# Output splines shared between ScalarE and VectorE, difference planes, and a new order of cross attention and tail

## The diff under test

Three of the four fold-and-clip parts of the output splines are computed by VectorE (`dve_clip`), with clips of the opposite sign; one stays on ScalarE. The basis itself is written as a plane (k+4), and only the plane below the middle (k) is masked; GpSimd subtracts the weights of k+4 from those of k, since B·1(x<m)·(w_k - w_k+4) + B·w_k+4 is the same sum. The squares go to two PSUM banks and no longer to SBUF. The orders of ScalarE, PE and VectorE in cross attention and behind it are rewritten; `widen` of both tiles comes ahead of both `down` products, and there are fewer idle matmuls there.

```diff
+DIFFERENCE_STEPS = [4, 5, 0, 1, NB, 6, 7, 2, 3]
...
+                self.by_dve = by_dve
+                self.fold_step, self.clipped_by_dve = ([[sem(f"{name}_{n}{t}{i}") if (t, i) in by_dve else None for i in range(2)] for t in range(NT)]
+                                                       for n in ("fold_step", "clipped_by_dve"))
                 self.masked = event(name + "_masked", NB)
-                self.order = STEPS
+                self.differences = differences
+                self.order = DIFFERENCE_STEPS if differences else STEPS
...
             def act_square(self, act, t, i):
-                await_(act, self.clipped, t, 2 * (i * self.groups // 2 + 1))
+                if (t, i) in self.by_dve:
+                    act.wait_ge(self.clipped_by_dve[t][i], 2)
+                else:
+                    n = i * self.groups // 2
+                    await_(act, self.clipped, t, 2 * (n + 1 - self.others(t, n)))
...
+            def dve_clip(self, dve, t, i):
+
+                at = self.part(i)
+                u, far, near = (buf[t][:, at] for buf in (self.u, self.far, self.near))
+                step = self.fold_step[t][i]
+                dve.wait_ge(*self.ready_in(t))
+                for k in range(4)[at]:
+                    nc.vector.tensor_scalar(self.u[t][:, k], self.source(t), 1.0 / H_GRID, 1.5 - k, ALU.mult, ALU.add).then_inc(step, 1)
+                dve.wait_ge(step, 2)
+                nc.vector.scalar_tensor_tensor(out=u, in0=u, scalar=-1.0, in1=u, op0=ALU.mult, op1=ALU.max).then_inc(step, 1)
+                dve.wait_ge(step, 3)
+                nc.vector.tensor_scalar(u, u, 2.0, None, ALU.subtract).then_inc(step, 1)
+                dve.wait_ge(step, 4)
+                nc.vector.scalar_tensor_tensor(out=u, in0=u, scalar=-1.0, in1=u, op0=ALU.mult, op1=ALU.max).then_inc(step, 1)
+                dve.wait_ge(step, 5)
+                nc.vector.tensor_scalar(near, u, 1.0, 0.0, ALU.subtract, ALU.min).then_inc(self.clipped_by_dve[t][i], 1)
+                nc.vector.tensor_scalar(far, u, 2.0, 0.0, ALU.subtract, ALU.min).then_inc(self.clipped_by_dve[t][i], 1)
...
             def dve_basis(self, dve, t, i):
                 far = self.far[t][:, self.part(i)]
                 basis, cube = self.squares(t, i)
+                wide, narrow = (cube, far) if (t, i) in self.by_dve else (far, cube)
                 await_(dve, self.cubed, t, 2 * i + 2)
-                nc.vector.tensor_tensor(basis, far, cube, ALU.subtract).then_inc(self.basis.sem, 1)
+                if self.differences:
+                    nc.vector.tensor_tensor(self.planes[t][:, 4 + 2 * i:6 + 2 * i], wide, narrow, ALU.subtract).then_inc(self.masked.sem, 2)
+                else:
+                    nc.vector.tensor_tensor(basis, wide, narrow, ALU.subtract).then_inc(self.basis.sem, 1)
 
             def dve_planes(self, dve, t, i):
                 basis, _ = self.squares(t, i)
-                await_(dve, self.basis, t, i + 1)
+                if self.differences:
+                    await_(dve, self.masked, t, 4 * i + 2)
+                else:
+                    await_(dve, self.basis, t, i + 1)
                 for n, k in enumerate(range(4)[self.part(i)]):
+                    if self.differences:
+                        nc.vector.scalar_tensor_tensor(out=self.planes[t][:, k], in0=self.source(t), scalar=H_GRID * (k - 1.5),
+                                                       in1=self.planes[t][:, k + 4], op0=ALU.is_lt, op1=ALU.mult).then_inc(self.masked.sem, 1)
+                        continue
...
-        out_kan = Splines("out_kan", lambda t: cross.o_feat[:, t], lambda t: (cross.flipped_out.sem, t + 1), 2, in_planes(x_kan.planes),
-                          temps=(ctx_kan.u, ctx_kan.far, ctx_kan.near), planes=ctx_kan.planes)
+        out_kan = Splines("out_kan", lambda t: cross.o_feat[:, t], lambda t: (cross.flipped_out.sem, t + 1), 2, beside(banks[5], banks[1]),
+                          temps=(ctx_kan.u, ctx_kan.far, ctx_kan.near), planes=ctx_kan.planes, by_dve=((0, 0), (0, 1), (1, 1)),
+                          differences=True)
...
+                pool.wait_ge(out_w_ready, NB + 1)
+                nc.gpsimd.tensor_tensor(kan_wo[:, 0:NB // 2].rearrange("p c o -> p (c o)"), kan_wo[:, 0:NB // 2].rearrange("p c o -> p (c o)"),
+                                        kan_wo[:, NB // 2:NB].rearrange("p c o -> p (c o)"), ALU.subtract).then_inc(out_w_ready, 1)
...
                 q_copies(0)
-                for u in range(4):
+                for u in range(5):
                     cross.act_exp(act, u)
                 cross.act_out(act, 2)
-                cross.act_exp(act, 4)
+                cross.act_exp(act, 5)
                 cross.act_out(act, 3)
-                cross.act_exp(act, 5)
+                cross.act_exp(act, 6)
                 v_to_sbuf()
-                for u in range(6, 8):
-                    cross.act_exp(act, u)
+                cross.act_exp(act, 7)
+                cross.act_exp(act, 8)
                 cross.act_out(act, 6)
-                cross.act_exp(act, 8)
+                cross.act_exp(act, 9)
                 cross.act_values(act, 0, 0)
                 cross.act_out(act, 7)
-                for u in range(9, 12):
+                for u in range(10, 12):
                     cross.act_exp(act, u)
                 cross.act_values(act, 0, 1)
                 cross.act_exp(act, 12)
@@ -855,26 +897,21 @@
                 cross.act_exp(act, 14)
                 cross.act_flip_out(act, 0)
                 cross.act_exp(act, 15)
-                out_kan.act_fold(act, 0, 0)
-                out_kan.act_distance(act, 0, 0)
                 cross.act_out(act, 14)
-                out_kan.act_clip(act, 0, 0)
-                cross.act_values(act, 1, 0)
-                out_kan.act_square(act, 0, 0)
-                cross.act_values(act, 1, 1)
-                out_kan.act_fold(act, 0, 1)
-                out_kan.act_distance(act, 0, 1)
-                out_kan.act_clip(act, 0, 1)
+                out_kan.act_tanh(act, 0)
+                act.wait_ge(cross.e_done, cross.heads_upto(len(cross.units)))
+                for i in range(2):
+                    out_kan.act_square(act, 0, i)
+                    cross.act_values(act, 1, i)
                 cross.act_flip_out(act, 1)
-                out_kan.act_square(act, 0, 1)
-                out_kan.act_tanh(act, 0)
-                for n in range(2):
-                    out_kan.act_fold(act, 1, n)
-                    out_kan.act_distance(act, 1, n)
-                    out_kan.act_clip(act, 1, n)
-                    out_kan.act_square(act, 1, n)
-                    if n == 0:
-                        out_kan.act_tanh(act, 1)
+                out_kan.act_fold(act, 1, 0)
+                out_kan.act_distance(act, 1, 0)
+                out_kan.act_clip(act, 1, 0)
+                act.wait_ge(out_kan.masked.sem, 2)
+                out_kan.act_square(act, 1, 0)
+                out_kan.act_tanh(act, 1)
+                act.wait_ge(out_kan.masked.sem, NB - 2)
+                out_kan.act_square(act, 1, 1)
                 bring_silu()
                 for t in range(NT):
                     norm3.act(act, t)
...
-                        c = STEPS[i]
+                        c = out_kan.order[i]
...
                 cross.pe_scores(pe, 0, 1, 2, 3)
+                rotate(1, 0)
                 kan_values(x_kan, 0, 0, range(0, 6))
-                rotate(1, 0)
+                cross.pe_turn(pe, 0)
                 kan_values(x_kan, 0, 0, range(6, 9))
                 await_(pe, roped, NT - 1)
-                cross.pe_turn(pe, 0)
-                kan_values(x_kan, 0, 1, range(0, 3))
                 cross.pe_turn(pe, 1)
                 cross.pe_scores(pe, 4, 5, 6, 7)
-                kan_values(x_kan, 0, 1, range(3, 9))
-                for u in range(2, 6):
-                    cross.pe_turn(pe, u)
+                cross.pe_turn(pe, 2)
+                cross.pe_turn(pe, 3)
+                kan_values(x_kan, 0, 1, range(0, 5))
+                cross.pe_turn(pe, 4)
+                kan_values(x_kan, 0, 1, range(5, 9))
+                cross.pe_turn(pe, 5)
                 cross.pe_scores(pe, 8, 9, 10, 11)
                 cross.pe_values(pe, 0, 0)
                 cross.pe_turn(pe, 6)
@@ -1065,37 +1104,30 @@
                 cross.pe_turn_out(pe, 0)
                 cross.pe_turn(pe, 10)
                 cross.pe_turn(pe, 11)
-                cross.pe_turn(pe, 12)
                 cross.pe_flip(pe, 0)
-                cross.pe_turn(pe, 13)
-                cross.pe_turn(pe, 14)
-                cross.pe_values(pe, 1, 0)
-                cross.pe_values(pe, 1, 1)
-                cross.pe_turn(pe, 15)
-                cross.pe_values(pe, 1, 2)
-                cross.pe_values(pe, 1, 3)
+                for u in range(12, 16):
+                    cross.pe_turn(pe, u)
+                for g in range(HG):
```

(66 more changed lines are left out.)

## The program it belongs to

```python
x = x + self_attention(layernorm(x))            # softmax, + skip * I - centre * uniform
qkv = kan(concat(layernorm(x), ctx, ctx), qkv_base_w, qkv_spline_w * qkv_scaler)
q, k, v = split(qkv); q, k = rope(q), rope(k)
o = softmax(q @ k.T / sqrt(8) + mask) @ v
x = x + kan(o, out_base_w, out_spline_w * out_scaler)
x = x + (silu(n @ wg.T) * (n @ wu.T)) @ wd.T    # n = layernorm(x), weights int / 127

def kan(x, base_w, w):                          # 8 cubic B-splines of spacing 0.4
    return silu(x) @ base_w.T + bases(x) @ w.T
```

## Where the time went without the edit

| | before |
|---|---|
| time, median of 2 runs | 121.2 us (120.98 to 121.41) |
| the profiled execution: its time, its span | 121.5 us, 119.7 us |
| spans of the 8 cores | 118.5 to 119.7 us |
| mean granted TensorE clock | 0.955 to 0.971 |
| busy of the span: PE, VectorE, ScalarE, GpSimd | 81%, 65%, 59%, 44% |
| chain that ended last, by engine | PE 44%, VectorE 24%, ScalarE 24%, issue 6% |

### Profiler output for the unedited kernel

One profiled execution on the slowest core, in us unless ns is written; L12 is line 12 of the kernel. 1 busy time (PEld: TensorE's weight loads), 2 busy tenths in 40 slices (PEclk: granted clock), 3 DMA queues, 4 the chain that ended last, 5 costly groups with the idle time before them and its releaser, 6 DMA issues.

```text
span 119.7 us, 2541 instructions; the slowest of 8 cores (118.5 to 119.7 us)
## 1 busy us (share of the span) xinstructions
PE 96.7 (81%) x867; PEld 72.6 (61%) x867; DVE 77.4 (65%) x271; ACT 70.9 (59%) x192; POOL 53.0 (44%) x73
## 2 busy tenths in 40 slices
PE   6997979879569989899996987699685949945762
PEld 2354546656336988899994966366563617744451
DVE  0913961849998469975934798495872868968120
ACT  4028991599746682799440465959599799802020
POOL 7143899999999999056000399200000033000000
PEclk9999985999976999999999999999999995899999
DMA  3899999999920000000000000000000000000001
GB/s 109 148 233 245 297 325 305 285 314 308 342 90 8 0 0 5 0 0 0 5 0 0 0 3 5 0 0 0 0 8 0 0 0 0 0 5 0 0 0 44
DMA packets 5436, 9.23 MB, mean 77 GB/s; under 512 B 432, under 2 KB 4528, under 8 KB 5424
## 3 DMA queue, kind: packets, MB, share of 16 engines
q1 hardware_dynamic: 5424, 9.08, 26.8%
HBM read 8.95 MB, written 0.13 MB: 76 GB/s over the span
## 4 chain that ended last, share of the span: by engine, by line
PE 44%; DVE 24%; ACT 24%; issue 6%; DVEq 0%; ACTq 0%
ACT probs L316 11%; PE bank L926 10%; PE bank L294 7%; PE bank L176 6%; PE bank L937 5%; PE bank L374 4%; DVE self_row_max L438 3%; ACT keys L352 3%; PE bank L329 2%; DVE bank L460 2%; PE bank L425 2%; DVE ctx_kan_far L533 2%; DVE ctx_kan_planes L547 2%; PE bank L971 2%; ACT ctx_kan_u L498 1%
## 5 line engine op out<-in xcount | busy, mean ns | idle before, releaser
L683 POOL TENSOR_TENSOR spl<-spl,scaler 128x384 f32<-128x384 f32 x24 | 23.4, 998 | 3.9 <-DMA spl<-in_spline 3.9
L329 PE MATMUL bank<-first,probs 128*128 128x128 f32 x112 | 20.0, 300 | 3.9 <-ACT probs L316 2.6
L329 PEld LDWEIGHTS bank<-first,probs 128*128 128x128 f32 x112 | 13.0, 147 | 10.4 <-ACT keys L352 3.9
L316 ACT ACTIVATE probs<-bank,cross_row_max 128x256 f32<-128x256 f32 x32 | 13.1, 499 | 6.8 <-DVE cross_row_max L460 6.8
L346 DVE COPY keys<-bank 128x512 f32<-128x512 f32 x19 | 13.0, 688 | 6.1 <-PE bank L329 6.0
L176 PE MATMUL bank<-idle_in 128*128 128x512 bf16 x41 | 15.3, 465 | 1.2 <-DVE idle_in L1135 1.2
L460 DVE CUSTOM_DVE_ANT_0 bank<-bank,mask_q 128x256 f32<-128x256 f32 x32 | 12.5, 459 | 3.5 <-PE bank L294 3.5
L316 ACT ACTIVATE probs<-bank,self_row_max 128x128 f32<-128x128 f32 (+1 forms) x32 | 11.0, 456 | 1.1 <-DVE self_row_max L438 1.1
L234 ACT ACTIVATE norm_xt<-bank 128x128 f32<-128x128 f32 x6 | 1.6, 277 | 16.4 <-PE bank L230 16.4
L525 POOL TENSOR_TENSOR ctx_kan_planes<-ctx_kan_planes,cross_o_feat 128x128 f32<-128x128 f32 x2 | 1.0, 493 | 23.2 <-ACT ctx_kan_planes L492 23.2
L438 DVE TENSOR_REDUCE self_row_max<-bank 128x2 f32<-128x512 f32 (+1 forms) x12 | 7.8, 684 | 5.0 <-PE bank L294 5.0
(11 more groups left out here) (136 smaller groups left out, 207.9 us busy)
## 6 DMA issues: line engine op xcount, KB each, us to landing
spl<-in_spline SPq DMA_DIRECT2D x12, 384.0 KB, 11.4
out_w<-in_out_w SPq DMA_DIRECT2D x1, 640.0 KB, 13.3
base<-in_base SPq DMA_DIRECT2D x1, 576.0 KB, 12.7
rope_c<-in_rope SPq DMA_DIRECT2D x1, 576.0 KB, 13.8
ffn_i<-in_ffn SPq DMA_DIRECT2D x1, 576.0 KB, 14.0
scaler<-in_scaler SPq DMA_DIRECT2D x1, 384.0 KB, 5.5
uniform<-in_uniform SPq DMA_DIRECT2D x1, 256.0 KB, 9.2
mask_q<-in_mask_q SPq DMA_DIRECT2D x1, 256.0 KB, 12.0
```

What stands on the lines that cost most here:

```text
L316: nc.scalar.activation(probs[u % len(probs)][:, at], self.score_bank(u)[:, at], ACT.Exp, bias=self.row_max[t][:, h:h + 1], scale=self.sign ...
L329: last = nc.tensor.transpose(o[:, c:c + P], probs[u % len(probs)][:, (n * nk + kt) * P:(n * nk + kt + 1) * P], ident)
L683: nc.gpsimd.tensor_tensor(dst, spl[:, r, c], scaler[:, r], ALU.mult).then_inc(done, 1)
```

## On the chip

Faster: a run takes 3.8% less time than it did.

The kernel takes 116.94 us (median of 11 runs) against 121.95 us for the kernel before (10 runs); the ratio is 0.9615, with a 95% interval of 0.9575 to 0.9654. By that ratio it is faster by about 4.7 us. The medians, 5.0 us apart, are over all executions, while every ratio leaves out the disturbed, slower ones.

What follows compares the result with a forecast made beforehand. Behind the last scores the kernel was taken as bound by ScalarE, then VectorE, then TensorE's queue order. Savings of 2, 1.8, 2 and 1.5 us less a 1.8 us cost were summed to about -5.6 us: 115.6 us, range 113.4 to 118.4 us.

Steps and rivals of the forecast that it cites:

- The early order counts as nothing: Cross attention: the earlier reordering of turns and exponentials was counted as saving nothing.
- The tail order is worth 2 us: TensorE's tail: down(0), its gating and idle matmuls leave the second tile's transpose wait, part of widening enters; net -2 us.
- The halved masking is worth 1.8 us: Output splines: two maskings a part in place of four, 0.45 for 0.90 us, four times; -1.8 us.
- The first two clips fall into VectorE's idle time and hardly move the divide: Output splines: two clips moved to VectorE, estimated 1.8 us each, fall largely into 1.55 and 1.34 us of idle time.
- The third clip: Output splines: the last clip moved to VectorE costs 1.8 us on the path.
- Freed from clips, ScalarE no longer makes others wait, 2 us: ScalarE loses some 6 us of work, so VectorE's waits for squares and TensorE's for the gated plane go; -2 us.
- Interleaving the normalisations hides their small steps, worth 1.5 us: Normalisation of both tiles: interleaving them hides their small dependent steps; -1.5 us.
- the way to the other side: Strongest case for slower: held-up divide, lower tail clock and worse early order give 121.5 us; chance of slower 0.02.
- the half about the first tile's clips: Part of the slower case: the first tile's clips on VectorE hold up out(15) and the divide.
- The fall of the clock in the tail: Part of the slower case: fewer idle matmuls lower the clock; 24 widening and 12 down matmuls cost about double.

## Review

### Why the prediction was right in its sum and wrong in its parts

Forecast were 115.6 us, 113.4 to 118.4 us, from 5.6 us of saving (the terms as written add up to 5.5 us). About 4.7 us were measured. The main cause is the order of the queues: **with both new orders and the output splines left as they were, the kernel took 117.06 us (ratio 0.9591), and with the whole change 116.94 us (ratio 0.9615)**. Everything else in the change, on which most of my sum rested, adds nothing in sum. That the total came out near was in part luck: one gain that I had put at nothing stood in for others that were lost again.

- *The early order counts as nothing.* This step failed. Alone it took the kernel from 121.79 to 119.56 us. I had looked at busy shares there and at the rows of the last 30 us, and not at the 0.33 and 0.63 us for which scores waited on exponentials, nor at the block of value products that stood before the turns that feed them.
- *The tail order is worth 2 us.* Right in mechanism, a little small: alone it gave 2.5 us (119.16 us against 121.79 us, ratio 0.9796), and the way from normalised tile 1 to the last residual fell from 6.94 to 4.47 us. In the whole change it is 5.15 us, because of the interleaved normalisation (below).
- *The halved masking is worth 1.8 us.* Nearly right: masking all four planes again made the stretch from divide to residual 1.45 us longer.
- *The first two clips fall into VectorE's idle time and hardly move the divide.* Failed. They take 2.4 and 2.1 us, where I had 1.8, and not only the last copy but also the squares on ScalarE wait for them, and behind the squares, in the new order of ScalarE's queue, the copies of values. The stretch from the last scores up to the divide grew from 11.68 to 12.95 us. The third clip (96.36 to about 98.4 us, 2.05 us) was on the path, as said; its price alone was not tried.
- *Freed from clips, ScalarE no longer makes others wait, 2 us.* The waits did go: divide to residual fell by 2.95 us with everything in it. But 1.27 us of that had been paid ahead of the divide. Against the kernel with both orders, the halved masking and the squares in PSUM, but all clips on ScalarE, the clips with their orders leave 0.4 us at the residual of tile 1 (1.62 us lost ahead of the divide, 2.05 us won behind it).
- *Interleaving the normalisations hides their small steps, worth 1.5 us.* The hiding failed. The steps of tile 1 depend on each other and stand on the path; steps of tile 0 between them made it 3.35 for 2.96 us, and tile 0, now late, pushes its transpose and first widening into the chain: 5.15 us for the 4.47 us of the tail order with early tile 0. Together 1.07 us were lost behind the residual. But the same move takes tile 0's steps out from among the last cubes and planes, and from the residual of tile 0 to that of tile 1 it took 3.69 us, against 5.64 us before and 5.18 us with the halved masking and all clips on ScalarE. How much of that is the move was not tried alone, so its sum stays open.
- *Not in the sum at all:* the end behind the last residual, 1.96 us before and 2.67 us after (2.42 to 2.94 us over the eight cores).

So the clips, the masking, ScalarE's waits and the interleaving, for which I had 3.5 us of saving in sum, came to -2.95 + 1.27 + 0.39 + 0.68 + 0.69 = about 0, the end included, and the 2.2 us of the early order that I had left out stood in for most of it.

Of the way to the other side, the half about the first tile's clips came: the divide was held up, by 1.27 us. The early order was not worse but better. The fall of the clock in the tail did not come in the kernel after, but was near. With all four planes masked again, all eight cores had a lower clock there, and the tail took 6.85 us for 5.15 us; without the idle matmuls between the output steps of tile 1, one core of eight had it, with 6.49 us.

### What to carry to other kernels

Before moving work to an engine because it has idle time, look at what stands behind the moved work in that engine's queue, and at who waits for it in other queues: here two clips went where VectorE had 1.55 and 1.34 us of idle time, the squares and value copies behind them on ScalarE came late, and the divide was delayed by 1.27 us. Interleaving two chains of small dependent steps lengthens the urgent one (here 3.35 for 2.96 us) and makes the other late; set against that what the same steps cost where they stood before. A change that bundles orders and arithmetic should be tried with each alone: here the two orders gave as much as the whole change. And a sum that comes out near does not show that its terms are right.

### What the runs showed of the hardware

- **GpSimd slows VectorE where both read SBUF.** Before, the cube with both inputs in SBUF took 0.68 us when GpSimd's product for the gated plane ran at the same time (VectorE 97.05 us, GpSimd 96.95 to 98.04 us) and 0.42 us otherwise. After, one input is in PSUM, and beside GpSimd (98.46 to 98.92 us) it took 0.42 us. The first clip, all in SBUF, met GpSimd at 87.84 to 88.92 us: its maximum took 0.57 us for 0.43 and its clip 0.43 us for 0.29. The Trainium skill, "SBUF — State Buffer", section "SBUF: two separate sides", says that VectorE and GpSimd share one port pair, which is locked for a whole instruction, against a VectorE operation with two SBUF inputs or in a two-port mode. The trace agrees for the maximum and the cube, which have two SBUF inputs, and a cube that started ahead of GpSimd's product (96.70 us, before) took its usual 0.43 us; the clip has one input, so that it ran in a two-port mode is inferred.
- **TensorE's clock can fall behind a stretch of little work, and need not cost much.** After, core 4, TensorE was busy 0.68 us of the two from 88 us and idle for 1.83 us in one piece; the granted clock, by windows, then was (window, length, busy times of TensorE, weight loads, VectorE, ScalarE, GpSimd, then the clock):

```profile
88.00:90.00 2.00, 0.68 (x28) 0.41 (x16) 1.93 (x7) 0.63 (x3) 0.84 (x2) 1.00 0.00 0
90.00:92.00 2.00, 1.45 (x34) 1.04 (x34) 1.86 (x8) 0.40 (x3) 0.00 (x0) 1.00 0.00 0
92.00:94.00 2.00, 1.00 (x5) 1.00 (x6) 1.28 (x4) 0.95 (x3) 0.00 (x0) 0.57 0.00 0
94.00:96.00 2.00, 2.00 (x9) 1.73 (x9) 1.84 (x7) 1.05 (x4) 0.00 (x0) 0.50 0.00 0
96.00:98.00 2.00, 2.00 (x9) 1.62 (x8) 1.86 (x8) 1.88 (x5) 0.00 (x0) 0.50 0.00 0
```

  0.50 is the lower of its two levels, 1.2 for 2.4 GHz. Core 6 kept 1.00 from 86 to 100 us, though its TensorE had the same two idle gaps there (1.83 and 1.05 us), so these gaps do not bring the fall every time. From the scores of units 4 to 7 to the second residual it took 34.55 us, core 4 34.79 us: VectorE's queue, not TensorE, was the limit there for the most part, so that half the clock cost about 0.24 us. With all four planes masked again the same fall came in the tail, where TensorE is the path, and cost 1.7 us. The Trainium skill, "TensorE: Matmul & The Clock Gate", section "What's actually happening", says that the gate goes by how busy the array has been recently; the rows of core 4 agree, and core 6 shows that the rows alone do not tell when it falls.
- **The last store can end later with the same data.** The final wait for the output DMA was 1.2 us on all eight cores before, and 1.7 to 2.1 us after; from issue to landing, the second store took 1.5 to 1.6 us before and 2.0 to 2.5 us after. In the kernel after, and in the one without the idle matmuls between tile 1's output steps, each of the eight cores has one instruction packet in the DMA trace within about 1 us behind the issue of the second store (core 4: 113 to 114 us). With all four planes masked again the packet comes at the issue of the first store or just ahead of it (core 4: 114 to 115 us), and the final wait was 1.2 us. The other kernels have no such packet there, and 1.2 to 1.3 us. So the longer wait and a packet beside the second store go together on every core looked at; that it is the cause was not tried.
